# Seven half-size products for the third block of a Mamba-like layer on eight cores, and a fuller input stretch before them

**Profiler page.** The page is one execution under the profiler, slowest core; times in us unless marked ns, Lnnn a source line. Parts: engine busy times, 40 slices in busy tenths (PEclk is TensorE's granted clock), DMA queues, the critical chain, the costliest instruction groups (busy, mean ns, idle before and its releaser), DMA issues.

```text
span 2555.4 us, 50896 instructions; the slowest of 8 cores (2539.0 to 2555.4 us)
## 1 busy us (share of the span) xinstructions
PE 2471.7 (97%) x17008; PEld 1642.5 (64%) x17008; DVE 1657.0 (65%) x2603; ACT 837.3 (33%) x1398; POOL 395.1 (15%) x836
## 2 busy tenths in 40 slices
PE   7999999999999999999999999999999999999998
PEld 5544444445544446787668876788767886677864
DVE  6306775235447647678676886668866697666965
ACT  6542220003422004532146322453224441354312
POOL 2101212102022104100050000400013000220002
PEclk9999999999999999999999999999999999999999
DMA  9965889994475763688726896368862788438751
GB/s 216 213 175 148 246 241 208 225 210 108 124 247 161 185 220 132 189 241 242 249 92 199 263 243 224 101 211 259 252 206 89 236 271 237 144 124 244 253 181 42
DMA packets 180748, 501.46 MB, mean 196 GB/s; under 512 B 20880, under 2 KB 20880, under 8 KB 178448
## 3 DMA queue, kind: packets, MB, share of 16 engines
q1 hardware_dynamic: 167680, 457.83, 58.1%
q0 software_dynamic: 12816, 40.38, 10.8%
HBM read 458.27 MB, written 79.71 MB: 211 GB/s over the span
## 4 chain that ended last, share of the span: by engine, by line
PE 83%; DVE 6%; DMA 5%; issue 3%; ACT 1%; POOL 1%; SPq 0%; DVEq 0%; ACTq 0%; POOLq 0%
PE ps L842 33%; PE ps L921 8%; PE ps L654 7%; PE ps L862 6%; PE ps L887 6%; PE ps L876 6%; PE ps L900 6%; PE ps L768 4%; DMA wr<-s_w 4%; PE ps L700 4%; DVE tmp L1131 1%; DVE tmp L1134 1%; ACT tmp L1853 1%; PE ps L683 1%; DVE h L1151 1%
## 5 line engine op out<-in xcount | busy, mean ns | idle before, releaser
L842 PE MATMUL ps<-act,wr 128*128 128x256 bf16 x5760 | 684.8, 273 | 25.5 <-DMA wr<-s_w 12.4
L842 PEld LDWEIGHTS ps<-act,wr 128*128 128x128 bf16 x5760 | 559.5, 98 | 113.5 <-issue 35.3
L768 PE MATMUL ps<-xnT,wr 128*128 128x258 bf16 x2000 | 235.1, 275 | 19.9 <-DVE tmp L1134 13.4
L842 PE MATMUL ps<-tmp,wr 128*128 128x256 bf16 x1920 | 236.5, 273 | 4.3 <-ACT h L1792 4.2
L921 PE MATMUL ps<-xnT,wr 128*128 128x512 bf16 x1024 | 233.8, 382 | 1.5 <-DMA wr<-s_w 1.5
L768 PEld LDWEIGHTS ps<-xnT,wr 128*128 128x128 bf16 x2000 | 194.1, 98 | 60.1 <-issue 26.8
L654 PE MATMUL ps<-wo_sb,act 128*128 128x512 bf16 x1024 | 225.9, 379 | 0.0
L1792 ACT ACTIVATE h<-ps 128x256 f32<-128x256 f32 x300 | 114.4, 383 | 292.8 <-PE ps L842 284.7
L2026 POOL TENSOR_SCALAR sm<-sm 128x1 f32<-128x1 f32 x129 | 35.9, 278 | 1104.3 <-DVE sm L1082 1100.2
L842 PEld LDWEIGHTS ps<-tmp,wr 128*128 128x128 bf16 x1920 | 186.7, 98 | 28.5 <-issue 6.1
L921 PEld LDWEIGHTS ps<-xnT,wr 128*128 128x128 bf16 x1024 | 99.7, 97 | 119.5 <-issue 3.9
(11 more groups left out here) (200 smaller groups left out, 3522.1 us busy)
## 6 DMA issues: line engine op xcount, KB each, us to landing
wr<-s_w SPq DMA_DIRECT2D x480, 512.0 KB, 6.5
s_w<-wr SPq DMA_DIRECT2D x120, 512.0 KB, 10.3
wr<-s_w SPq DMA_DIRECT2D x240, 256.0 KB, 5.9
wr<-wst POOLq DMA_DIRECT2D x64, 512.0 KB, 14.9
h<-x SPq DMA_DIRECT2D x32, 512.0 KB, 8.8
o<-h SPq DMA_DIRECT2D x31, 512.0 KB, 6.8
h<-wst SPq DMA_DIRECT2D x11, 1024.0 KB, 11.0
x<-x SPq DMA_DIRECT2D x22, 512.0 KB, 8.0
```

The source lines that it names most:

```text
L768: i = e.matmul(bank(b + s)[:, 0:W], wt(n, (m % 2) * 8 + k), xt[:, k, s, :], start=(k == 0), stop=(k == 7))
L842: c = e.matmul(dst, w[:, k * 128:(k + 1) * 128], src[:, at:at + T], start=(k == 0 and x in (1, 2, 5)), stop=(k == 7), skip_group_check=True)
```

**Starting point.**

- time, median of 3 runs: 2558.82 us (2552.85 to 2998.17)
- profiled execution: its own time, and its span: 2556.94 us, 2555.4 us
- spans of the eight cores: 2539.0 to 2555.4 us
- busy: TensorE, VectorE, ScalarE, GpSimd: 97%, 65%, 33%, 15%
- first phase (0 to 584.5 us): TensorE busy, share of the DMA engines: 565.85 us, 0.89
- third block, U and D (584.5 to 742 us): TensorE busy, VectorE busy: 156.61 us, 84.03 us
- third block, A to Z (742 to 959 us): 215.52 us, 134.34 us
- fourth block, U and D (959 to 1083 us): 119.87 us, 87.59 us
- fourth block, A to Z (1083 to 1266 us): 173.20 us, 138.80 us
- one projection tile, one feed-forward tile, one transpose on TensorE: 6.91, 3.45, 0.45 us from start to start
- one U unit on TensorE; ScalarE before the taps and for SiLU: 1.79 us from start to start; 0.77 and 0.63 us
- VectorE: one tap, one statistics pass and its aggregation: 0.74 us; 0.70, 0.68 and 0.21 us

**Reference program.**

```python
# x: (16, 2048, 1024)
def attn(x, W_in, conv_w, conv_b, W_dt, A_proj, B_proj, C_proj, W_out):
    xz = x @ W_in.T                                # 2 x 2048 wide
    u, z = jnp.split(xz, 2, axis=-1)
    u = silu(depthwise_conv3(u, conv_w) + conv_b)
    A = -jnp.exp(A_proj)
    delta = softplus(u @ W_dt.T)
    dA = jnp.exp(delta @ A.T)                      # decay
    dBu = (delta @ B_proj.T) * u                   # input
    # over time: xs = dA * xs + dBu ;  ds = ds + u * xs   (xs from 0, ds from 1)
    y = (xs_seq @ C_proj) * z * ds_seq             # output product, gate
    return y @ W_out.T

x = x + layernorm(attn(layernorm(x), ...))
x = x + layernorm(layernorm(x) @ W[idx] + b[idx])  # idx: argmax(log_softmax(logits) + gumbel(u))
```

**Modification.** The third block's A, B and C units become seven half-size products, as in the blocks behind it, while its D units stay plain. The stored forms of the output weights (G) are made in the first phase instead of the second, and those of D (S) stay in the second. The projections, transposes and feed-forwards of block 0, and the projections of block 1, are laid into the U stretch of block 2; the transposes and first three feed-forwards of block 1 go into its D stretch and the last behind it. The U units of block 2 alternate between two pairs of PSUM banks where they had three. Index formulas, semaphore counts and the order of loads and stores follow. Cut to its core:

```diff
@@ -72,23 +71,25 @@
 
     out = []
     for tag, j in plain_tiles():
-        if ph >= 2 and tag != "U":
+        if ph >= 2 and tag != "U" or ph == 1 and tag not in "UD":
             continue
         out.append((tag, j))
         if ph == 0 and tag == "B" and j % 2 == 1:
             out += [("V", j // 2), ("X", j // 2), ("Y", j // 2)]
         if ph == 1 and tag == "D" and j % 2 == 1 and j >= 3:
             out.append(("S", (j - 3) // 2))
-        if ph == 1 and (tag, j) == ("B", 0):
-            out.append(("S", 7))
-        if ph == 1 and tag == "C" and j % 2 == 0 and j >= 2:
+        if ph == 0 and tag == "C" and j % 2 == 0 and j >= 2:
             out.append(("G", j // 2 - 1))
+    if ph == 0:
+        out.append(("G", 7))
     if ph == 1:
-        out.append(("G", 7))
+        out.append(("S", 7))
     if ph >= 2:
-        out += [("Q", e) for e in range(28)] + [("E", e) for e in range(56)]
+        out += [("Q", e) for e in range(28)]
+    if ph >= 1:
+        out += [("E", e) for e in range(56)]
         out += [("Z", 0), ("Z", 1)]
-    for d in range(4 if ph >= 2 else 0):
+    for d in range(4 if ph >= 1 else 0):
         if d > 0:
             out.append(("Z", 2 * d))
         out += [("K", 7 * d + e) for e in range(3)]
...
@@ -134,12 +135,17 @@
 
 
 FORM_AT = {"S": NT, "G": NT + 8, "V": NT + 16, "X": NT + 24, "Y": NT + 32}
-FORM_PH = {"S": 1, "G": 1, "V": 0, "X": 0, "Y": 0}
+FORM_PH = {"S": 1, "G": 0, "V": 0, "X": 0, "Y": 0}
+
+
+def done8(it):
+
+    return 8 * (it - 2)
 
 
 def su(it, i):
 
-    return 32 * (it - 3) + i
+    return 32 * (it - 2) + i - 8
 
 
 def su_step(i):
...
@@ -219,23 +225,17 @@
 
 
 def wo_bank(it, g):
-    if it == 0:
-        return (2, 6, 0, 0)[g]
-    if it == 1:
-        return 6 * (g % 2)
     return (0, 2, 4, 0)[g] if it == NIT - 1 else 6
 
 
 def h_bank(it, g):
     if it == 0:
-        return 0 if g < 2 else 4 + g
-    if it == 1:
-        return 0
+        return 4
     return 6 + g % 2 if it == NIT - 1 else 6
 
 
 def ff_bank(it, g):
-    return (2, 4, 0, 2)[g] if it == NIT - 1 else 6 * (it > 1)
+    return (2, 4, 0, 2)[g] if it == NIT - 1 else 6 if it > 0 else 4
 
 
 U_BANK = [2, 4, 6]
@@ -259,7 +259,9 @@
 
 
 def u_bank(it, m):
-    return U_BANK[u_ring(it, m)] if it < 3 else 2 * (m % 3)
+    if it == 2:
+        return 2 * (m % 2)
+    return U_BANK[u_ring(it, m)] if it < 2 else 2 * (m % 3)
 
...
@@ -755,12 +736,14 @@
                         e.wait_ge(v_xa, xapp(it + 1))
                     if it == NIT - 1:
                         e.wait_ge(v_c, 6)
-                if it == 2 and m in (0, 2):
-                    e.wait_ge(v_h, 2 + m)
-                if it > 3 and m < 3:
+                if it == 2 and m == 1:
+                    e.wait_ge(v_y, 32)
+                if it == 2 and m >= 2:
+                    e.wait_ge(v_conv, 32 * it + 2 * (m - 2) + 2)
+                if it > 2 and m < 3:
                     e.wait_ge(v_11, su(it - 1, 29 + m) + 1)
                     e.wait_ge(a_s[4], su(it - 1, 29 + m) + 1)
-                if m >= 3 or it == 1:
+                if (m >= 3 or it == 1) and it != 2:
                     e.wait_ge(v_conv, 32 * it + 2 * (m - 3) + 2)
                 b = u_bank(it, m)
                 for k in range(8):
...
@@ -952,44 +946,59 @@
                     wo_tile(0, 0)
                     x_tile(2, 2)
                     x_tile(2, 3)
+                    u_unit(2, 0)
+                    u_unit(2, 1)
                     wo_tile(0, 1)
-                    for m in range(16):
-                        if m in (2, 6):
-                            wo_tile(0, 2 + m // 6)
-                        if m in (9, 13):
-                            h_tile(0, m // 13)
-                        if m in (11, 15):
-                            ff_tile(0, m // 15)
-                        u_unit(2, m)
+                    u_unit(2, 2)
+                    u_unit(2, 3)
+                    h_tile(0, 0)
+                    u_unit(2, 4)
+                    ff_tile(0, 0)
+                    wo_tile(0, 2)
+                    u_unit(2, 5)
+                    h_tile(0, 1)
+                    u_unit(2, 6)
+                    ff_tile(0, 1)
+                    wo_tile(0, 3)
+                    u_unit(2, 7)
+                    h_tile(0, 2)
+                    u_unit(2, 8)
+                    ff_tile(0, 2)
+                    u_unit(2, 9)
+                    h_tile(0, 3)
+                    wo_tile(1, 0)
+                    u_unit(2, 10)
+                    ff_tile(0, 3)
+                    wo_tile(1, 1)
+                    u_unit(2, 11)
+                    u_unit(2, 12)
+                    wo_tile(1, 2)
+                    u_unit(2, 13)
+                    u_unit(2, 14)
+                    wo_tile(1, 3)
+                    u_unit(2, 15)
                 else:
                     for m in range(16):
-                        if m in (int(it > 3), 5, 10):
+                        if m in (1, 5, 10):
                             wo_tile(it - 1, m // 5)
                         u_unit(it, m)
-                        if m == 0 and it > 3:
+                        if m == 0:
                             product(it - 1, 31, 3)
                     wo_tile(it - 1, 3)
 
                 for m in range(16 if ph < 2 else 0):
+                    if ph == 1 and m % 2 == 0:
+                        if m in (4, 8, 12):
+                            ff_tile(1, m // 4 - 1)
+                        if m in (2, 6, 10, 14):
+                            h_tile(1, m // 4)
                     if ph == 1:
-                        if m in (2, 4):
-                            h_tile(0, 1 + m // 2)
-                        if m in (4, 6):
-                            ff_tile(0, m // 2)
-                        if m in (8, 10, 12, 14):
-                            wo_tile(1, m // 2 - 4)
-                    if ph == 1 and m == 0:
-
-                        n = N[ph, "D", 0]
+                        n = N[ph, "D", m]
                         wait_weights(e, n)
-                        dt_unit(it, 0, n, 0, 12)
-                        wait_weights(e, n + 1)
-                        dt_unit(it, 1, n + 1, 0, 12)
-                        dt_unit(it, 0, n, 12, 16)
-                        dt_unit(it, 1, n + 1, 12, 16)
+                        dt_unit(it, m, n)
                     elif ph == 0 and m < 2:
                         dt_unit(1, m, N[ph, "D", m])
-                    elif ph == 0 or m > 1:
+                    else:
                         n = N[ph, "D", m]
                         wait_weights(e, n)
                         for b in its:
@@ -1005,28 +1014,24 @@
                 if ph >= 2:
                     for unit_, x in su_rest(7):
                         product(it, unit_, x)
+                if ph >= 1:
                     ff_tile(it - 1, 3)
-                for i in range(8, 24 if ph >= 2 else 8):
+                for i in range(8, 24 if ph >= 1 else 8):
                     for unit_, x in su_step(i):
                         product(it, unit_, x)
-                if ph >= 2:
+                if ph >= 1:
                     for unit_, x in su_rest(23):
                         product(it, unit_, x)
 
-                for m in range(16 if ph < 2 else 0):
+                for m in range(16 if ph == 0 else 0):
                     n = N[ph, "A", m]
-                    if ph == 1:
-                        if m in (1, 3, 5, 7):
-                            h_tile(1, m // 2)
-                        if m in (2, 4, 6, 8):
-                            ff_tile(1, m // 2 - 1)
                     for b in its:
                         wait_weights(e, n)
                         a_unit(b, m, n)
                         wait_weights(e, n + 1)
                         b_unit(b, m, n + 1)
 
-                for p in range(8 if ph >= 2 else 0):
+                for p in range(8 if ph >= 1 else 0):
                     for q in ((0, 1), (), (2,), (3,), (4,), (5,), (6,), (7,))[p]:
                         n = N[ph, "Z", q]
                         wait_weights(e, n)
...
                         z_unit(it, 2 * q + 1, n)
                     for unit_, x in su_step(24 + p):
                         product(it, unit_, x)
-                if ph >= 2:
+                if ph >= 1:
                     for unit_, x in su_rest(31)[:2 if it + 1 < NIT else 3]:
                         product(it, unit_, x)
 
-                for p in range(8 if ph < 2 else 0):
+                for p in range(8 if ph == 0 else 0):
                     n = N[ph, "C", 2 * p]
                     wait_weights(e, n)
...
@@ -1516,37 +1525,69 @@
                     gumbel()
                 elif ph == 1:
                     wo_stats(0, 0)
+                    taps(2, 0)
                     h_sum(0, 0)
                     h_stats(0, 0)
-                    for m in range(16):
-                        if m in (0, 2, 6):
-                            wo_stats(0, (0, 2, 6).index(m) + 1)
```

(232 more changed lines are left out.)

196 lines of the change are left out of this document (65 added, 131 removed).

**Estimate beforehand.** The prediction took TensorE, busy 97% of the span, to bound the kernel. Minus 10, plus 20, plus 3 us gave 13 us over 2558.8 us, so 2572 us; it predicted 2571 us, with a range of 2548 to 2588 us.

**After the run.** New time over old: 1.0172, so slower.

The changed kernel takes 2600.61 us (median of 4 executions, 2597.01 to 2605.39), where the kernel before took 2552.85 and 2558.82 us. Its ratio to the kernel before is 1.0172, with a 95% interval of 1.0146 to 1.0197: slower by 1.7%, some 44 us. The prediction of 2571 us (2548 to 2588) had the direction and missed the size.

What follows compares the result with a forecast made beforehand.

Steps and rivals of the forecast that it cites:

- The saving: Third block's products on TensorE: seven half-size products replacing full unit pairs take 8 to 12 us off.
- The input stretch: Third block's stretch holding all eight projections and four feed-forwards: TensorE waits on chains now lying close add about 20 us.
- the halo copy: Start of the third block's input units: they follow the x transposes directly, leaving about 5 us open on TensorE.
- three transposes: Third block's input units: transposes right behind one wait for its ScalarE work and their normalization, 2.7 us each.
- three or four projections: Same stretch: they wait for sums that VectorE reaches behind taps, statistics or forms, 2 to 3 us each.
- The first phase: First stretch of the kernel: eight more stored forms, on DMA engines busy nine tenths of it, add 2 to 3 us.
- The sum: Whole kernel: minus 10, plus 20, plus 3 gives 13 us more than 2558.8 us, so 2572 us.
- The other way: Whole kernel: input stretch keeps 1 us idle, third block's products wait less than the fourth's; 15 us gained, 2544 us.

**Why the direction was right and the size wrong.**

**The cause.** The change made the kernel about 44 us slower, and the main loss is in the third block's input stretch, which took 145.6 us where its work at full clock is 100.6 us; with the step-size stretch behind it, it lost 44.3 us against the kernel before. Work that TensorE had to do anyway was laid so closely that each piece stood behind the answer of another engine to the piece ahead of it. On the slowest core this was 35 us of waits and 12 us at a lower granted clock. The other two parts that the change touches nearly cancel: plus 10.7 us in the first phase, minus 10.0 us in the products.

**The saving (forecast 8 to 12 us): right.** The forecast was that seven half-size products in place of two full units take 8 to 12 us off the third block. Seven products of 6.11 us against 6.9 us for two full units would give 19 us for 24 pairs. The fourth block, which already worked so, had shown about 9 us of waits in it. The third block's products became 10.0 us cheaper, of which 0.87 us only moved behind the next block's first input unit.

**The input stretch (forecast 20 us): the step that failed; right in kind, mis-sized; it cost 44.3 us.** The forecast added up 5 us for the halo copy that the first input units need, 2.7 us at each of three transposes, and 2 to 3 us at three or four projections. The first two were there: 5.5 us for the halo, 2.8 us each at three transposes. Four projections waited 1.7, 5.2, 6.9 and 3.7 us. Two things were left out.

- Waits of 5.2 and 6.9 us ahead of two projections of block 1, where 2 to 3 us were forecast. They were counted as taps and statistics that VectorE must work off. In truth VectorE was idle, for 12.8 us at one place, the last 5 us of them with the projection's result there: its next instruction was a sum that needed a normalization of ScalarE, behind an input unit that came only after the projection whose statistics were wanted. With the sums moved behind the statistics alone these waits fell to 0.65 and 2.3 us and the stretch to 133.1 us (ratio to the kernel before 1.0101, 1.0057 to 1.0144). With ScalarE's normalizations one unit earlier alone, which frees the transposes and the sums at once, it fell to 125.5 us (1.0073, 1.0024 to 1.0122). Both together gave 125.0 us. So some 20 of the 44 us were two orders.
- The clock. The forecast priced matmuls at full clock. After waits of a few us the granted clock fell, to 0.88 of full in the mean of the stretch, and a projection that takes 7.07 us took 9.70 us behind a wait of 5.2 us: about 12 us more. Where the waits shrank the clock rose on the same core, to 0.94 with the sums moved, 0.92 with the normalizations earlier and 0.95 with both orders changed. The Trainium skill, in "TensorE: Matmul & The Clock Gate", section "What's actually happening", has the gate pass either half or all of the clock's pulses, by how busy TensorE has been; the trace agrees: in that projection single weight loads start 0.43 us apart for some 5 us, twice the 0.216 us at which matmuls follow each other at full clock.

The rest, some 24 us above the work, stayed with both orders changed. On the same core it is then 18.6 us of waits (the halo 4.7 us, taps 2.3 us, feed-forwards for their transposed tiles 3.5 us, four projections 8.1 us) and 7.1 us of slower matmuls. No run removed the halo wait or gave the input units their third pair of PSUM banks back. Moving block 1's projections among the step-size units took away their waits, but only 3.6 us of the stretches' time: the three waits of 6.5 us together gave way to 5.1 us in which input units, and the one projection left among them, waited for the taps. What the kernel would gain with each of these waits gone is open.

**The first phase (forecast 2 to 3 us): wrong in size; it was 10.7 us.** The forecast priced eight more stored forms on nearly full DMA engines at 2 to 3 us. What it missed is who stands behind a late transfer. With only the forms moved into the first phase of the old kernel, that phase grew from 584.6 to 596.1 us, and all eight cores showed the same single wait ahead of a gate unit (5.3 to 11.2 us): VectorE stood 12.8 to 18.7 us at statistics of x, whose load took 23.7 to 28.5 us from issue to landing where it had taken 14.0 to 14.8 us. Issuing this load six weight tiles earlier in the changed kernel removed that wait on all eight cores and uncovered the same one, of 1.3 to 11.2 us, at the next load, with no gain.

**The sum.** Minus 10, plus 20, plus 3 was forecast; minus 10.0, plus 44.3, plus 10.7 was measured. That the forecast had the direction was no luck, as its largest term was the one that decided. The other way, a gain of 15 us with nearly all waits hidden, was out of reach for a second reason: as an estimate from the same stretches, an input stretch without any loss would have left minus 10.0 and plus 10.7, no gain at all.

**What to carry to other kernels.**

When fixed orders on several engines are merged, do not sum an engine's work to find its delay: for each instruction that waits, ask which later one of the waited-for engine it hangs on, and what stands behind it meanwhile. An instruction that nobody needs soon, a final sum or the statistics of the next block, belongs behind those that TensorE waits for. Price a stretch with many short waits at the lower clock too: here 35 us of waits brought 12 us more.

**What was not expected of the hardware.**

- A wait of a few us on TensorE can lower the clock for what follows: a group of 32 matmuls took 9.70 us behind a wait of 5.21 us, and 8.75 us behind one of 2.31 us, where it takes 7.07 us. But the wait just before does not settle it. In the changed kernel a group behind a wait of 1.72 us ran at full clock and one behind 6.89 us took 7.98 us; with the sums moved, one behind 3.52 us took 7.07 us.
- Eight stores of 512 KB more while the DMA engines were full (share 0.99 before and 1.00 with them, on core 6 from 422 us to the end of the phase) kept one load of x from VectorE for up to 19 us. The data moved per us hardly rose there (225 GB/s against 222), and the load took 28.5 us to land in place of 14.0 us. That it stood behind the added stores is the likely reason, and is argued, not shown.
